# Attention of the third feed-forward: weights scaled before the value product, turned value product in two row halves, two-byte band

**Profile.** One profiled execution on the slowest core, in us unless ns is written; L12 is line 12 of the kernel. 1 busy time (PEld: TensorE's weight loads), 2 busy tenths in 40 slices (PEclk: granted clock), 3 DMA queues, 4 the chain that ended last, 5 costly groups with the idle time before them and its releaser, 6 DMA issues.

```text
span 6614.2 us, 79385 instructions
## 1 busy us (share of the span) xinstructions
PE 4857.1 (73%) x31579; PEld 3760.9 (57%) x31628; DVE 3538.9 (54%) x8602; ACT 1994.7 (30%) x4164; POOL 1075.8 (16%) x784
## 2 busy tenths in 40 slices
PE   5868686855888888873576868667777877777488
PEld 4656565644555555652465858555445555456367
DVE  7686868634444444447356565654454445444423
ACT  2232222222333333320233232314333444333122
POOL 4040404032111111102500000001111011110333
PEclk8777787867888888885787878778888888888699
DMA  9000000022000000001200000000000000000155
GB/s 249 1 1 1 0 1 1 1 102 85 1 1 1 1 1 1 1 6 31 56 1 1 1 1 1 1 2 1 1 1 1 1 1 1 1 1 1 54 143 141
DMA packets 140659, 147.53 MB, mean 22 GB/s; under 512 B 7792, under 2 KB 127986, under 8 KB 139776
## 3 DMA queue, kind: packets, MB, share of 16 engines
q1 hardware_dynamic: 118880, 124.40, 6.6%
q0 software_dynamic: 21408, 18.05, 1.6%
HBM read 83.57 MB, written 59.76 MB: 22 GB/s over the span
## 4 chain that ended last, share of the span: by engine, by line
PE 51%; DVE 34%; ACT 8%; POOL 3%; issue 3%; DMA 1%; SPq 0%; DVEq 0%; POOLq 0%; ACTq 0%
PE banks_lane L779 3%; PE banks_lane L773 3%; DVE weights L1116 3%; PE banks_lane L417 2%; DVE work L1116 2%; PE banks_lane L2991 2%; PE banks_lane L2962 2%; PE banks_lane L3477 2%; PE banks_lane L2895 2%; PE banks_lane L1725 2%; PE banks_lane L2979 2%; PE banks_lane L767 2%; ACT work L3056 2%; PE banks_lane L2966 2%; PE banks_lane L2944 1%
## 5 line engine op out<-in xcount | busy, mean ns | idle before, releaser
L417 PE MATMUL banks_lane<-constants,work 128*128 128x128 f32 x920 | 191.7, 357 | 419.1 <-DVE work L403 163.0
L417 PE MATMUL banks_lane<-constants,weights 128*128 128x128 f32 x612 | 124.4, 344 | 441.3 <-DVE weights L403 137.7
L417 PEld LDWEIGHTS banks_lane<-constants,work 128*128 128x128 f32 x920 | 146.9, 185 | 487.3 <-DVE work L403 139.5
L397 POOL TENSOR_TENSOR weights<-weights,constants 128x4 f32<-128x4 f32 x80 | 82.8, 1035 | 2068.2 <-DVE weights L392 2068.2
L417 PEld LDWEIGHTS banks_lane<-constants,weights 128*128 128x128 f32 x612 | 90.3, 176 | 467.2 <-issue 202.4
L3056 ACT ACTIVATE work<-banks_lane,weights 128x192 f32<-128x192 f32 (+1 forms) x512 | 248.4, 495 | 292.6 <-DVE weights L3138 292.6
L397 POOL TENSOR_TENSOR work<-work,constants 128x4 f32<-128x4 f32 x72 | 73.4, 1019 | 1259.4 <-DVE work L392 1259.4
L3146 POOL TENSOR_TENSOR weights<-weights,constants 128x16 f32<-128x16 f32 x64 | 185.5, 2898 | 528.7 <-DVE weights L3069 528.7
L3134 DVE TENSOR_REDUCE weights<-banks_lane 128x2 f32<-128x384 f32 (+1 forms) x256 | 122.4, 520 | 262.6 <-PE banks_lane L2966 262.6
L2991 PE MATMUL banks_lane<-work 128*128 128x64 f32 x1792 | 229.5, 285 | 9.2 <-ACT work L3017 9.2
L788 ACT COPY work<-banks_lane 128x512 f32<-128x512 f32 x192 | 104.9, 588 | 422.3 <-PE banks_lane L767 422.1
(11 more groups left out here) (768 smaller groups left out, 12346.1 us busy)
## 6 DMA issues: line engine op xcount, KB each, us to landing
work<-experts_dram_l_ffn SPq DMA_DIRECT2D x39, 964.0 KB, 4.9
room_l_ffn<-work SPq DMA_DIRECT2D x30, 1188.0 KB, 13.9
work<-experts_dram_l_ffn SPq DMA_DIRECT2D x23, 512.0 KB, 3.5
weights<-weights_dram SPq DMA_DIRECT2D x1, 4833.5 KB, 14.0
work<-room_l_ffn SPq DMA_DIRECT2D x36, 132.0 KB, 4.2
weights<-weights_dram SPq DMA_DIRECT2D x1, 4112.0 KB, 13.5
weights<-room_l_ffn SPq DMA_DIRECT2D x26, 132.0 KB, 4.3
weights<-weights_dram SPq DMA_DIRECT2D x1, 3378.0 KB, 11.2
```

The source lines that it names most:

```text
L397: pool.tensor_tensor(n.rstd, n.rstd, c("neghalf", cols=(0, n.rstd.shape[1])), ALU.pow).then_inc(*u.pool.step(name))
L417: done = pe.transpose(bank[0:rows, t * P:(t + 1) * P], block, c("ident"))
```

**Timings so far.**

- time, median of 3 runs: 6617.57 us (6614.47 to 6620.97)
- the profiled execution: time, span: 6615.48 us, 6614.2 us
- granted TensorE clock, mean over the span: 0.804
- TensorE matmuls, busy: 4857.1 us (73%)
- TensorE weight loads, busy: 3760.9 us (57%)
- VectorE, busy: 3538.9 us (54%)
- ScalarE, busy: 1994.7 us (30%)
- GpSimd, busy: 1075.8 us (16%)
- chain of work that ended last, by engine: TensorE 51%, VectorE 34%, ScalarE 8%, GpSimd 3%

**Reference program.**

```python
def _layer(x, wqkv, qs, ksc, wo, lg, lb, w1, b1, w2, b2):      # DIM 128, 8 heads of 64, WINDOW 64
    h = shift_token(x)
    q, k, v = jnp.split(h @ wqkv, 3, axis=-1)
    q, k, v = (to_heads(q), to_heads(k), to_heads(v))
    q = l2norm(q) * qs
    k = l2norm(k) * ksc
    q, k = rotary_xpos(q, k)
    o = local_attention(q, k, v)       # softmax(8 q k^T) v over the keys from i - 64 to i
    o = o.transpose(0, 2, 1, 3).reshape(b, n, INNER)
    x = x + o @ wo
    h = shift_token(x)
    ...                                # layer norm, gated GELU of 341 columns
    x = x + h @ w2 + b2
    return x
```

**Modification.** The exponentials are multiplied by their inverse sums in place, before they are turned, by a new function `weights_dve`. The value product has its operands exchanged: a head's values (128 x 64) are the stationary operand and the turned weights (128 x 128) the moving one, and two heads write the two halves of the rows of one block of columns of a bank. The result is then already turned; ScalarE copies it out after each step, and the row buffer, its transposes and their copy go. The band is copied once, at the program's start, into the two-byte masks, and the matmul that writes it takes the two-byte identity.

```diff
-MASKS = [("ident", P), ("first", 4 * P), ("later", 4 * P), ("turned", 3 * P)]
+MASKS = [("ident", P), ("first", 4 * P), ("later", 4 * P), ("turned", 3 * P), ("band", 192)]
...
         dve.tensor_copy(self("ident"), c("ident")).then_inc(*u.dve.step())
+        dve.tensor_copy(self("band"), c("band")).then_inc(*u.dve.step())
...
@@ pe
         for n, (t, group) in enumerate(L2_FFN_STEPS):
-            pe.wait_ge(*u.act.at(f"probs{t}_{group}"))
+            pe.wait_ge(*u.dve.at(f"weights{t}_{group}"))
             self.turn_pe(pe, u, t, group, n)
...
             if group == 1:
-                pe.wait_ge(*u.dve.at(f"row{t}_1"))
-                for j in range(L2_FFN_PAIRS):
-                    made = pe.transpose(b[3][:, cols_of(j)], m.row[:, cols_of(j)], c("ident"))
-                made.then_inc(*u.pe.step(f"oT{t}"))
-                yield f"out rows{t}"
-                pe.wait_ge(*u.act.at(f"oT{t}"))
+                pe.wait_ge(*u.act.at(f"oT{t}_1"))
@@ scores_pe
         for side in range(2):
-            pe.matmul(both[side], c("ident"), per_tile(c("band", cols=(lo, L2_FFN_SPAN)), 2), start=True, stop=False)
+            pe.matmul(both[side], self.masks("ident"), per_tile(self.masks("band")[:, lo:L2_FFN_SPAN], 2), start=True, stop=False)
@@ turn_pe
             pt, pg = L2_FFN_STEPS[n - 1]
-            pe.wait_ge(*u.dve.at(f"row{pt}_{pg}"))
+            pe.wait_ge(*u.act.at(f"oT{pt}_{pg}"))
@@ values_pe
-        for hh in range(4):
-            at = (4 * group + hh) * L2_FFN_HD
+        for j in range(2):
             for side in sides:
-                made = pe.matmul(u.banks[2][:, hh * L2_FFN_HD:(hh + 1) * L2_FFN_HD], m.turned[n % 2][:, 4 * side + hh, :],
-                                 m.v[:, t - 1 + side, at:at + L2_FFN_HD], start=side == sides[0], stop=side == 1)
+                for half in range(2):
+                    hh = 2 * j + half
+                    at, rows = (4 * group + hh) * L2_FFN_HD, slice(half * L2_FFN_HD, (half + 1) * L2_FFN_HD)
+                    made = pe.matmul(u.banks[2][rows, cols_of(j)], m.v[:, t - 1 + side, at:at + L2_FFN_HD],
+                                     m.turned[n % 2][:, 4 * side + hh, :], start=side == sides[0], stop=side == 1)
@@ act
             yield f"turn{t}_{group}"
+            act.wait_ge(*u.pe.at(f"values{t}_{group}"))
+            act.copy(m.oT[:, 2 * group * P:2 * (group + 1) * P], b[2][:, 0:2 * P]).then_inc(*u.act.step(f"oT{t}_{group}"))
             yield f"values{t}_{group}"
             if group == 1:
-                act.wait_ge(*u.pe.at(f"oT{t}"))
-                act.copy(m.oT, b[3][:, :]).then_inc(*u.act.step(f"oT{t}"))
-                yield f"out rows{t}"
                 yield f"out{t}"
@@ dve
         for n, (t, group) in enumerate(L2_FFN_STEPS):
+            if n == 0:
+                self.weights_dve(dve, u, t, group, n)
...
             if n + 1 < len(L2_FFN_STEPS):
                 self.softmax_dve(dve, u, *L2_FFN_STEPS[n + 1])
             yield f"turn{t}_{group}"
-            these = slice(4 * group, 4 * group + 4)
-            dve.wait_ge(*u.act.at(f"probs{t}_{group}"))
-            dve.reciprocal(m.inv[:, t, these], m.sums[:, t, these]).then_inc(*u.dve.step())
-            dve.wait_ge(*u.pe.at(f"values{t}_{group}"))
-            dve.wait_ge(*u.dve.last())
-            dve.tensor_tensor(heads64(m.row)[:, these, :], heads64(b[2][:, 0:4 * L2_FFN_HD]), over(m.inv[:, t, these], L2_FFN_HD),
-                              ALU.mult).then_inc(*u.dve.step(f"row{t}_{group}"))
+            if n + 1 < len(L2_FFN_STEPS):
+                self.weights_dve(dve, u, *L2_FFN_STEPS[n + 1], n + 1)
             yield f"values{t}_{group}"
...
+    def weights_dve(self, dve, u, t, group, n):
+
+        m, lo, these = self.lanes[u.lane], self.keys_of(t)[1], slice(4 * group, 4 * group + 4)
+        dve.wait_ge(*u.act.at(f"probs{t}_{group}"))
+        dve.reciprocal(m.inv[:, t, these], m.sums[:, t, these]).then_inc(*u.dve.step())
+        dve.wait_ge(*u.dve.last())
+        probs = m.probs[n % 2][:, :, L2_FFN_BACK + lo:2 * P]
+        dve.tensor_tensor(probs, probs, over(m.inv[:, t, these], L2_FFN_SPAN - lo), ALU.mult).then_inc(
+            *u.dve.step(f"weights{t}_{group}"))
```

More of the change, by code:

```diff
@@ L2834, in __init__ @@
         self.top, self.sums, self.inv = (arena.take(TILES, L2_FFN_HEADS) for _ in range(3))
-        self.row, self.oT = arena.take(L2_FFN_INNER), arena.take(L2_FFN_INNER)
-        self.n = self.row.rearrange("p (t d) -> p t d", d=P)
+        self.n, self.oT = arena.take(TILES, P), arena.take(L2_FFN_INNER)
         self.xT, self.hT = self.shifted[:, 0:SEQ], self.v[:, 0, :]
@@ L2844, in __init__ @@
     def __init__(self, run, w, arena, Y, lanes):
-        self.c, self.weights, self.Y, self.lanes = run.c, w, Y, lanes
+        self.c, self.masks, self.weights, self.Y, self.lanes = run.c, run.masks, w, Y, lanes
         self.rope = [{name: arena.take(TILES, L2_FFN_HD) for name in ("cos_q", "sin_q", "cos_k", "sin_k")}
@@ L2956, in scores_pe @@
     def scores_pe(self, pe, u, t, group):
-        m, c = self.lanes[u.lane], self.c
+        m = self.lanes[u.lane]
         at, lo = self.keys_of(t)
```

**After the run.** The kernel now needs 1.6% less time.

The changed kernel took 6512.85 us (median of 4 runs, 6501.72 to 6537.19) against 6619.27 us of the kernel before (4 runs). The ratio is 0.9844, 95% interval 0.9815 to 0.9873: some 103 us less. The forecast was 6445 us, 173 us less than the 6617.6 us that it started from.

A forecast was written before the change was run, and what follows sets the result against it. The prediction took TensorE to fill the attention, busy 92.97 of 107.00 us in one stretch. From 6617.6 us it took 250 us of TensorE's work and added 77 us of new waiting: 6445 us, range 6370 to 6520.

The forecast's parts named there:

- What TensorE loses: Attention, 128 steps of four heads: cheaper band 122 us, shorter value product 90, dropped row transposes 38; in all 250 us.
- the forecast's terms: TensorE's attention savings: band 1.04 us and value product 0.8 a later-tile step, row transposes 0.60 us a tile.
- What comes back: Attention: TensorE newly waits for the scaling and ScalarE's copy, about 0.6 us in each step, 77 us in all.
- ScalarE's late copy: Copy out of the values bank queues behind the other lane's exponentials, delaying the next transposes; 131 us if unhidden.
- The forecast other side: Attention lanes hide neither scaling (154 us) nor copy (131 us): 285 us back against 250, about 6653 us; slower: chance 0.05.

**Why the prediction was right in direction and too large in size.**

**The main cause.** The kernel became about 103 us faster because the attention of the third feed-forward was bound by TensorE's work (busy for 22.85 of the 24.43 us in which the two lanes go through a tile), and the change takes a third of that work away. This period of a tile fell to 20.17 us. The kernel before, with the band alone in two bytes, was already some 88 us faster; where its clock stayed full its period fell by 3.87 us, as much as the band's work. The changed kernel with the band back in fp32 was about 81 us faster than before. The two gains don't add up, since behind TensorE's work stands a chain of exponentials, scaling and maxima, which the change itself makes longer, and since the clock answers too. The measured 6512.85 us lies near the slow end of the forecast's range of 6370 to 6520.

**What TensorE loses: forecast 250 us, nearly borne out.** The forecast put the band at 1.04 us a step (four heads of one tile; a period has four steps); by the starts of its records it was 0.97. The value product was to fall from 1.90 to an estimated 1.1 us by two heads side by side in the rows' halves; it took 1.09. The Trainium skill, page "TensorEngine Tiling (Array Packing)", section "When to Use Tiling", says that a stationary operand of at most 64 columns allows two tiles side by side; this trace agrees, 16 records in 1.09 us with moving operands of 128 columns, where 16 records of 64 had taken 1.90. With the scaling left out and the copy out of the values bank moved to VectorE, TensorE's busy time in a period was 15.14 us against 22.85 before, 7.7 less; the forecast's terms give 4 x 1.84 + 2 x 0.60 = 8.6. Part of the difference is that by the starts of the next records the value product gave back 0.71 us and not 0.8. Take as an attention stretch the time from the end of a pair's projections to the end of its first lane's attention: 103.1 us in the kernel before, 87.6 in the changed one, eight times. The eight stretches of that kernel, in which TensorE's old holes shrank as well, were 246.5 us shorter than before.

**What comes back: forecast 77 us, and this is the step that missed, by its size.** The forecast said that TensorE's new waiting behind the scaling and behind ScalarE's late copy would be 0.6 us a step. Of the 250 us only 129 arrived in the eight stretches, so 121 came back there instead of 77. Two terms make it up. The first is the waiting itself: the period is 20.17 us, and 15.91 without scaling and with the copy on VectorE, a difference of 4.26; less the clock's 1.65, that is 2.61 us or 0.65 a step, close to the forecast 0.6. The second is the granted clock, which the forecast left out. TensorE idled 1.03 and 1.25 us around one value product, the clock then fell to 0.50 (1.2 GHz) for 3.30 us, and the turning took 1.94 instead of 1.09 us. With eight transposes of the identity put into the hole, whose result nothing reads, the clock stayed at 1.00, the period was 1.65 us shorter, and the eight stretches were 17 us shorter; the whole kernel was some 31 us faster than the changed one, of which 23 are seen in this stage. The changed kernel shows the same price by itself: in the first of its eight stretches the clock stayed full behind the same gaps, and the period was 18.59 us. The Trainium skill, page "TensorE: Matmul & The Clock Gate", section "What's actually happening", describes two clock states, 1.2 and 2.4 GHz, set by how busy the engine has been; the trace agrees, with stretches at 0.50 and at 1.00. At 14 places the clock's term is about 22 us, an estimate from 14 x 1.58. The other 99 of the 121 us are waiting, more than 77, as in the first tile of each pair single waits for the scaling were up to 3.8 us; these weren't isolated.

**What came back outside: 27 us that the forecast had at nothing.** The forecast took the whole change of the kernel from the attention stretches. The stretches between them grew by 11 us, and in the profiled execution the program took 3.5 us more ahead of them and 12.8 us more behind. So of the 71 us that the profiled execution fell short of the forecast 173, 44 lie in the stretches and 27 elsewhere.

**Which chain holds TensorE.** The forecast named two, the scaling between the exponentials and the turning, and ScalarE's copy queued behind the other lane's exponentials. With the scaling left out the kernel was some 88 us faster than the changed one; with the copy moved to VectorE some 48 us, of which 25 are seen in the stretches; with both TensorE was busy for 15.14 of 15.91 us. In each of these the full clock came back too, so they have to be compared at full clock: 18.59 us a period as changed, 17.11 without the scaling, 18.60 with the copy moved, 15.91 with both. So the scaling's wait is shown by itself, 1.48 us. The copy's wait is shown only once the scaling is gone, 1.20 us; moved alone, the copy gained nothing but the clock, since it opened a wait of 1.00 us before the projection.

**The forecast other side.** It was put at 6653 us, if neither wait were hidden at all, so that 285 us came back. It didn't come: 121 us came back in the stretches, and the lanes hid more than half.

**What stays open.** Why the clock falls at one place and not at another with the same gaps: neither the length of the gaps nor the work next to them tells the two apart here. Why the stretches between the attentions grew by 11 us: they grew by 5 to 12 us in every changed kernel that was tried, with the band alone changed too. And what the 12.8 us behind the stage are. They recur: that part of the program took 571.7 us in the one trace of the kernel before and 584.5 to 587.7 us in the seven others, and in all seven GpSimd's gathers of a later block stopped for 14.0 to 14.2 us, which they didn't in the kernel before. What all seven have in common is the band copied into the masks at the start; no run tells whether that is the reason.

**What to carry to other kernels.**

When work is taken off a saturated engine, add the clock's answer to the sum: gaps that the full queue survived at full clock can be followed by half clock afterwards, at some places and not at others. Compare experiments at equal clock before giving a gain to a chain: moving the copy shortened the period by 1.57 us, and at equal clock by nothing. Follow the queue of every engine that a new wait passes through, because a short copy can stand behind another lane's long operations. Two edits that relieve the same engine should be priced together, since the second meets the chain that the first has uncovered.

**What the runs showed of the hardware.**

- The clock fell after gaps far shorter than the stretch it cost, but not each time: in the changed kernel gaps of 1.03 and 1.25 us around 1.09 us of work were followed by 3.30 us at 0.50, at both such places of seven stretches out of eight. In the first stretch the same gaps were followed by full clock. With the scaling left out, gaps of 0.68 and 1.24 us at the same place were never followed by half clock, and with the band back in fp32 neither was a single gap of 1.88 us.
- The same gap of 1.58 us ahead of the projection left the clock full in the kernel before (1.16 us for the projection). With the band alone in two bytes it was followed by half clock (2.08 us) at one of its two places in a stretch and by full clock (1.16 us) at the other, 22 us on.
- Added work that computes nothing shortened the stage: with eight transposes of the identity in the hole the clock stayed at 1.00, the period fell from 20.17 to 18.52 us, and the eight stretches fell by 17 us.
